# A two-layer convolution and recurrence kernel: products of ones on PE at the start, W_in's bias by products, another set-up order, W_out in six products, and hs ahead of x2 at the turn

## The chip, the core and the metric

The kernel runs on one core of a Trainium2 chip. A core has five engines with a queue each: PE (TensorE, matrix products into PSUM; the profile lists its weight loads apart, as PEld), DVE (VectorE), ACT (ScalarE), POOL (GpSimd) and SP (SyncE, which here only issues transfers). They run side by side and wait for each other on semaphores. The metric is the device time of one execution in microseconds (us).

## The reference

The input x has 16 images of 16 by 16 positions with D = 96 channels, in float32. Two layers follow each other:

```
# layer 0
p     = layernorm(x) @ w_in + b_in                    # 96 -> 192
local = depthwise 3x3 convolution of p
mixed = 0.25 * (four exponential scans of local, both ways along rows and columns) + local
x     = x + layernorm(mixed) @ w_out + b_out          # 192 -> 96
x     = x + gelu(layernorm(x) @ w1 + b1) @ w2 + b2    # 96 -> 384 -> 96
# layer 1
xn = layernorm(x);  u = xn @ Wu + bu;  g = sigmoid(xn @ Wg + bg)
h  = 0;  eight times:  h = g * (h @ A) + (1 - g) * u
x  = x + h
x  = x + gelu(layernorm(x) @ mlp_w1 + mlp_b1) @ mlp_w2 + mlp_b2
```

## The kernel before

**Tiling and phases.** Two images make a tile of 512 positions; there are TILES = 8 tiles. Phase 0 (`body0`, layer 0) runs over the tiles in a software pipeline: one call `body0(i)` of an engine works on several tiles at once. Tile n = i + 2 gets its first statistics and normalization, f = i + 1 the W_in product, c = i the convolution's taps, m = i - 1 the mixing and W_out, g = i - 2 the MLP's first product, and e = i - 3 its second. `body0` is called for i from -2 to 8; then comes `turn` (the end of phase 0 with the first recurrence of phase 1), then phase 1 (`body1`, layer 1). Each engine has its own `body0`, `turn` and `body1`, and within an engine the order of the text is the order of work. `peeled(i, k)` marks what is done in call k alone: that is where the set-up sits.

**Precision.** W_in, the MLPs' first products and the gates are made of three passes in fp32r: each operand is split into a high part and a low part, and high by high, low by high and high by low are added up. The low parts are a subtraction on POOL or DVE. The other products are float32.

**W_in.** `wi_h` and `wi_l` are the split of a folded matrix: rows 0 to 95 are (I - 1/D) diag(n1_g) w_in, and row 96 is n1_b @ w_in + b_in, which the row of ones in `xh1` (partition 96) multiplies. `setup_w_in` on PE (L918) makes it in one product (L924) of `lhs_w` (97 x 97, with a last row of zeros and a one) and `w0`, whose row 96 gets b_in by three small transfers on ACT's queue (L463 and L467); ones, zeros and the pads are written by POOL (L301 to L310). DVE makes `lhs_w` (L714, L716) and takes the product apart (L721, L723).

**The start's set-up.** On ACT, call -1 ends with `setup_on` (four scaled copies, the gains and biases of the mixed layernorm), `first_taps` of tile 0 (L562, tap 0 of both channel groups) and `normalize1` (L552); call 0 with `setup_w_out`, `setup_w1`, `setup1` (constants copied out of PSUM), `normalize1` and `first_taps` of tile 1. On PE, call 0 has `setup_w_out` (L934 to L940, which waits for ACT's four copies), the transposes (L966), `setup1` (L948 to L953, which waits for the left sides that POOL makes in `setup_lhs1`), W_in's first half `w_in_a` (L1058), `setup2` (L959), W_in's second half `w_in_b` (L1067). `w_in_b` waits for all taps of the tile before. On POOL, `setup_lhs1` and `setup_w1_low` (L343, L348) stand in call 0 behind the low part of tile 1's input (L321).

**The taps.** DVE applies taps 1 to 8 of the convolution to two groups of channels, `cA` and `cB` (L774), with the first statistics of tile n (L700, `stats`) around tap 1.

**W_out.** `mixed` is transposed on PE (L1135, L1137); ACT copies the result to `mcA` (channels 0 to 127 of four chunks of positions) and `mcB` (the other 64 channels of both images, L599 and L600); PE then multiplies each chunk with `woA` (L1153) and adds the second group with `woB0` or `woB1` (L1155), which hold the 64 rows in the upper or the lower half and zeros in the other. `w_out_bank` is one bank of PSUM with 4 x 96 columns. DVE then makes `x2` (L825) and its statistics.

**The turn.** The recurrence starts with hs (`first_h`, L845) from `th` and `nu`, which ACT makes of the gates (L630, L633). PE's `rec_step` (L1032) and DVE's `step` (L838) then alternate for seven steps, with the last tiles' MLP products (L988 for the second, L971 to L973 for the first) between them. `ln3_low(1)` (L743) makes the low part of tile 1's normalized input for phase 1; the last second MLP product of phase 0 goes into the bank that it reads, and waits for it.

Of the kernel before, what the change touches and what calls it, by code (L numbers as in the profile page):

```python
# [46 lines left out]
P = 128  # L47
# [36 lines left out]
W0_EARLY = 576  # L84
B_IN = COLS.index("b_inA")
B_IN_DMAS = 3
W1 = {"Wu": (0, 96), "Wg": (96, 192), "A": (192, 288), "m1": (288, 672), "m2": (672, 960)}
# [7 lines left out]
def peeled(i, k):  # L95

    return isinstance(i, int) and i == k
# [12 lines left out]
def build(nc, x, cols_d, rows_d, w0_d, w1_d, mix_d, ident_d, out):  # L110
# [3 lines left out]
    with ExitStack() as ctx:  # L114
# [23 lines left out]
        w1_f, m1_f, ug_f = sb("w1_f", 384), sb("m1_f", 384), sb("ug_f", 2 * D)  # L138
        lhs_w = sb("lhs_w", D + 1)

# [4 lines left out]
        woA_f, woB_f = sb("woA_f", D), sb("woB_f", D)  # L145
        woA, woB0, woB1 = sb("woA", D), sb("woB0", D), sb("woB1", D)
        a_half, lhs_ug, lhs_m1 = sb("a_half", D), sb("lhs_ug", D), sb("lhs_m1", D)
# [5 lines left out]
        def col(name, n=P):  # L153
# [31 lines left out]

            "cols_loaded", "ident_loaded", "w_in_loaded", "b_in_loaded", "rows_loaded", "w0_loaded", "w0_rest_loaded", "mix_loaded",
            "w1_loaded", "ones_set", "pads_zero", "x_rows_set", "p_zero", "lhs_ready", "lhs_psum", "wi_ready",
# [112 lines left out]
        def _(pool):  # L300
            pool.memset(ones[:, :], 1.0).then_inc(s["ones_set"], 1)  # L301
            for constant, value in ((power, -0.5), (minus, -1.0)):
                pool.memset(constant[:, :], value).then_inc(s["ones_set"], 1)
            for zeroed in (woB0, woB1):
                pool.memset(zeroed[:, :], 0.0).then_inc(s["pads_zero"], 1)
            pool.wait_ge(s["ones_set"], 3)
            for k, (row, value) in enumerate(((lhs_w[D:D + 1, 0:D], 0.0), (lhs_w[D:D + 1, D:D + 1], 1.0),
                                              (w0[D:D + 1, P + HB:3 * P - HB], 0.0))):
                pool.wait_ge(s["pads_zero"], 2 + k)
                pool.memset(row, value).then_inc(s["pads_zero"], 1)  # L310
            pool.wait_ge(s["pads_zero"], 5)
            ones_row = ones[D:D + 1, :].unsqueeze(1).broadcast_to([1, CHUNKS, P])
# [58 lines left out]
            def body0(i):  # L371
                n, f, c, m, g = i + 2, i + 1, i, i - 1, i - 2
                if tile_known(f) and not peeled(f, 0):
                    pool.wait_ge(s["x1_split"], 2 * f + 2)
                    wait(pool, s["p_psum"], 2 * f)
                    split_low(xl1, xc1, xh1).then_inc(s["x1_lo"], 1)
                if peeled(i, 0):
                    setup_lhs1()
                    setup_w1_low()
                if tile_known(g):  # L380
                    pool.wait_ge(s["x2_split"], 2 * g + 2)
                    wait(pool, s["hid_psum"], 3 * g)
                    split_low(xl2, xc2, xh2).then_inc(s["x2_lo"], 1)
                if tile_known(g):
                    add_row(x_tile(g), x2[:, :], rows[:, D:2 * D], s["x2b_ready"])
                if tile_known(n):
                    pool.wait_ge(s["var1_ready"], n + 1)
                    wait(pool, s["xn1_ready"], 4 * n)
                    inverse_std(rs1, var1, s["ln1_step"])
                if tile_known(m):  # L390

                    pool.wait_ge(s["varm_ready"], m + 1)
                    inverse_std(rsm, varm, s["lnm_step"])
                    if peeled(i, 1):
                        setup2()

                    pool.wait_ge(s["var2_ready"], m + 1)
                    minus_mean(ng2, st2, s["ln2_step"])
                    inverse_std(rs2, var2, s["ln2_step"])
                    wait(pool, s["tr2_done"], m)  # L400
                    pool.wait_ge(s["ln2_step"], 2 * m + 2)
                if tile_known(m):
                    normalize(xn2, x2, ng2, rs2, s["xn2_ready"])
                if tile_known(c):

                    pool.wait_ge(s["x_loaded"], 16 * c + 16)
                    if peeled(i, 0):
                        setup_w_out()
                        pool.wait_ge(s["brow_ready"], 1)
                    wait(pool, s["x2_ready"], 4 * c)  # L410
                    add_row(xb[:, :], x_tile(c), brow[:, :], s["xb_ready"])
# [47 lines left out]
        def _(act):  # L459
            act.dma_start(cols[:, :], cols_d).then_inc(s["cols_loaded"], 16)  # L460
            act.dma_start(ident[:, :], ident_d).then_inc(s["ident_loaded"], 16)

            act.dma_start(w0[D:D + 1, 0:P], cols_d[:, B_IN:B_IN + 1].rearrange("p k -> k p"),  # L463
                          allow_slow_non_contiguous=True)\
               .then_inc(s["b_in_loaded"], 16)
            for at, lo in ((P, 0), (3 * P - HB, HB)):
                act.dma_start(w0[D:D + 1, at:at + HB], cols_d[lo:lo + HB, B_IN + 1:B_IN + 2].rearrange("p k -> k p"),  # L467
                              allow_slow_non_contiguous=True).then_inc(s["b_in_loaded"], 16)
            act.dma_start(rows[:, :], rows_d.broadcast_to([P, 3 * D])).then_inc(s["rows_loaded"], 16)
# [34 lines left out]
            def setup1():  # L504
# [8 lines left out]
                for j in range(HJ):  # L513
                    act.activation(B[f"m1_{j}"], bank[5][:, 2 * D + 2 + j:2 * D + 3 + j], ACT.Identity,
                                   bias=col(f"m1_{j}")).then_inc(s["l1_copied"], 1)
                act.activation(ug_f[0:D, :], bank[5][0:D, 0:2 * D], ACT.Copy).then_inc(s["l1_copied"], 1)
                act.wait_ge(s["l1_psum"], 2)
                act.activation(m1_f[0:D, :], bank[4][0:D, 0:384], ACT.Copy).then_inc(s["l1_copied"], 1)
# [46 lines left out]
            def body0(i):  # L565
# [36 lines left out]
                first_w_in = peeled(i, -1)  # L602
                if first_w_in:
                    setup_on()
                    first_taps(f)
                if peeled(i, 0):
                    setup_w_out()
                    setup_w1()
                    setup1()
                if peeled(i, 1):  # L610
# [7 lines left out]
                if tile_known(g) and not is_last(g):  # L618
                    gelu0(g, (6, 7, 6), (2,))
                if not first_w_in:  # L620
                    first_taps(f)
# [70 lines left out]
        def _(dve):  # L692
# [17 lines left out]
            def setup_lhs():  # L710
# [4 lines left out]
                                  ALU.add, ALU.mult).then_inc(s["lhs_ready"], 1)  # L715
                dve.tensor_copy(lhs_w[0:D, D:D + 1], col("n1_b", D)).then_inc(s["lhs_ready"], 1)  # L716

            def setup_w_in():
# [41 lines left out]
            def body0(i):  # L760
# [18 lines left out]
                if peeled(i, -1):  # L779
                    setup_lhs()  # L780
                    setup_w_in()
                if tile_known(n):
                    dve.wait_ge(s["x_loaded"], 16 * n + 16)
                    wait(dve, s["ln1_step"], n)
                    stats(st1, var1, pairs(x_tile(n)), D, EPS0, s["bn1_step"], s["var1_ready"], n,
                          between=lambda grp: tap(1, [grp]))
                else:
                    tap(1)
# [4 lines left out]
                if peeled(i, TILES):  # L793
                    ln3_low(0)
                tap(4)
                tap(5)

# [17 lines left out]
                tap(7, [1])  # L815
                tap(8)
                if tile_known(m):
                    dve.wait_ge(s["xb_ready"], m + 1)
# [37 lines left out]
            def turn():  # L856

                first_h(0)
                for k in range(3):
                    step(0, k)  # L860
                residual3(TILES - 2, bank[7])
                step(0, 3)
                step(0, 4)
                ln3_stats(2, between=lambda h: step(0, 5, [h]))
                ln3_low(1)
                step(0, 6)
# [42 lines left out]
        def _(pe):  # L909
# [8 lines left out]
            def setup_w_in():  # L918

                pe.wait_ge(s["w_in_loaded"], 16)  # L920
                pe.wait_ge(s["b_in_loaded"], 16 * B_IN_DMAS)
                pe.wait_ge(s["pads_zero"], 5)
                pe.wait_ge(s["lhs_ready"], 2)
                pe.matmul(bank[5][0:D + 1, 0:384], lhs_w[0:D + 1, :], wc0("w_in", n=D + 1), start=True, stop=True)\  # L924
                  .then_inc(s["lhs_psum"], 1)

# [145 lines left out]
            def body0(i):  # L1072
                f, m, g, e = i + 1, i - 1, i - 2, i - 3
                if peeled(i, 1):
                    pe.wait_ge(s["wo_copied"], WO_COPIES)
                    pe.wait_ge(s["l1_copied"], L1_COPIES)
# [69 lines left out]
                if tile_known(m):  # L1146
                    pe.wait_ge(s["mc_ready"], 2 * m + 2)
                    if peeled(m, 0):
                        pe.wait_ge(s["wo_ready"], 3)
                    wait(pe, s["x2_split"], 2 * m)  # L1150
                    for k in range(CHUNKS):
                        im, a = k // 2, k % 2
                        pe.matmul(w_out_bank(m)[:, k * D:(k + 1) * D], mcA[:, k * P:(k + 1) * P], woA[:, :],  # L1153
                                  start=True, stop=False)
                        last = pe.matmul(w_out_bank(m)[:, k * D:(k + 1) * D], mcB[:, a * P:(a + 1) * P],  # L1155
                                         (woB0, woB1)[im][:, :], start=False, stop=True)
                    last.then_inc(s["wout_done"], 1)
# [172 lines left out]
```

## Time and profile before

| | us |
|---|---|
| two timed runs | 263.69 and 273.23 |
| their median | 268.46 |
| profiled execution | 266.67 |
| span of that execution in the trace | 264.8 |

All rows below come from the one profiled execution; the 1.87 us between its time and its span lie before the first and after the last instruction. Times count from the start of the span. A row's "x4" is a count of instructions; a 32-bit product appears as two instructions, each with its own weight load. Ends of matrix products are modelled and overlap the next one's start.

### The profile page before, as it was taken

Reading aid. Unit: us, or ns where it says so; the run is one execution under the profiler, and the core shown is the slowest. Engines: PE = TensorE matmul, PEld = TensorE weight load, DVE = VectorE, ACT = ScalarE, POOL = GpSimd, SP = SyncE. Lnnn points to the kernel's source line nnn. Section 1 sums busy time; section 2 is a strip of 40 time slices with the busy share of each in tenths; the row PEclk is TensorE's granted clock in tenths of the full one; section 3 lists DMA queues with packets and bytes.
Section 4 is the critical chain, followed back from the end, with each engine's and each line's share of the span. In section 5 each row is a group of like instructions: output and inputs, shape, how many; then the busy total and the mean of one; then the engine's idle time right before and its main releaser. Section 6 shows DMA issues by size and latency. Waiting matters only on the chain.

```text
span 264.8 us, 4116 instructions
## 1 busy us (share of the span) xinstructions
PE 233.9 (88%) x1374; PEld 188.0 (71%) x1374; DVE 189.2 (71%) x466; ACT 132.1 (50%) x296; POOL 125.0 (47%) x158
## 2 busy tenths in 40 slices
PE   0868875999999999998979778999999999999965
PEld 0657663787879797977758555787878787878664
DVE  5494699798989888994244567868695959585810
ACT  3453755666666674546712533626363544543342
POOL 6118349485857674747440708151615253515130
PEclk9999999999999999999968999999999999999999
DMA  5621000000000000000000000000000100010010
GB/s 167 190 77 41 2 2 0 0 1 2 0 2 1 0 4 0 0 2 0 0 2 1 0 0 0 2 0 30 5 31 0 32 0 30 0 32 1 30 32 30
DMA packets 5925, 4.99 MB, mean 19 GB/s; under 512 B 816, under 2 KB 5648, under 8 KB 5904
## 3 DMA queue, kind: packets, MB, share of 16 engines
q1 hardware_dynamic: 5168, 4.49, 5.6%
q10 hardware_dynamic: 736, 0.23, 0.4%
q8 instruction: 11, 0.18, 0.3%
q14 instruction: 10, 0.08, 0.1%
HBM read 3.15 MB, written 1.57 MB: 18 GB/s over the span
## 4 chain that ended last, share of the span: by engine, by line
PE 70%; DVE 12%; issue 7%; POOL 5%; ACT 3%; DMA 1%; ACTq 1%; DVEq 0%; POOLq 0%
PE bank L1032 9%; PE pM L988 6%; PE pM L1218 6%; PE bank L1118 6%; PE pA L1032 6%; PE bank L966 5%; PE pM L971 4%; PE pM L972 3%; PE pM L973 3%; PE bank L1153 3%; DVE st L700 2%; PE bank L1155 2%; PE pA L1058 2%; PE bank L1067 2%; POOL xl L321 2%
## 5 line engine op out<-in xcount | busy, mean ns | idle before, releaser
L324 POOL TENSOR_TENSOR rs<-var,power 128x4 f32<-128x4 f32 x32 | 32.4, 1012 | 55.2 <-DVE var L704 55.1
L774 DVE SCALAR_TENSOR_TENSOR cA<-pA,cols,cA 128x528 f32<-128x528 f32 x56 | 42.3, 755 | 0.1
L774 DVE SCALAR_TENSOR_TENSOR cB<-bank,cols,cB 128x256 f32<-128x256 f32 x64 | 30.3, 474 | 0.0
L838 DVE SCALAR_TENSOR_TENSOR q<-th,bank 96x256 f32<-96x256 f32 x48 | 20.0, 418 | 14.2 <-PE bank L1032 13.4
L321 POOL TENSOR_TENSOR xl<-xc,xh 96x512 fp32r<-96x512 f32 x15 | 19.0, 1270 | 20.2 <-ACT xh L474 20.1
L966 PE MATMUL bank<-ident,xn 128*96 128x128 f32 x128 | 20.4, 284 | 5.7 <-POOL xn L331 3.4
L1218 PEld LDWEIGHTS pM<-w,hid 128*128 128x128 f32 x192 | 24.3, 192 | 1.2
L1032 PE MATMUL pA<-q,a_half 96*96 96x256 f32 x96 | 24.8, 380 | 0.2
L1218 PE MATMUL pM<-w,hid 128*128 128x96 f32 x192 | 24.3, 272 | 0.0
L1118 PE MATMUL bank<-local,mix 128*128 128x384 f32 x64 | 22.1, 488 | 0.5 <-ACT local L572 0.5
L988 PEld LDWEIGHTS pM<-w,hid 128*128 128x128 f32 x168 | 21.9, 204 | 0.6
L988 PE MATMUL pM<-w,hid 128*128 128x96 f32 x168 | 22.2, 284 | 0.0
L966 PEld LDWEIGHTS bank<-ident,xn 128*96 128x96 f32 x128 | 14.5, 132 | 10.8 <-issue 4.6
L685 ACT ACTIVATE xh<-bank 96x512 fp32r<-96x512 f32 x8 | 4.7, 592 | 30.3 <-PE bank L966 30.3
L473 ACT ACTIVATE xc<-bank 96x512 f32<-96x512 f32 x15 | 9.2, 612 | 20.4 <-PE bank L966 20.4
L534 ACT ACTIVATE hid<-pM,bias 128x512 f32<-128x512 f32 x23 | 15.0, 691 | 8.1 <-PE pM L973 8.1
L1032 PEld LDWEIGHTS pA<-q,a_half 96*96 96x96 f32 x96 | 14.1, 163 | 4.6 <-DVE q L838 1.4
L1118 PEld LDWEIGHTS bank<-local,mix 128*128 128x128 f32 x64 | 11.5, 190 | 7.1 <-ACT local L572 0.8
L838 DVE SCALAR_TENSOR_TENSOR q<-th,pA 96x256 f32<-96x256 f32 x32 | 12.8, 414 | 4.0 <-PE pA L1032 3.3
L1153 PE MATMUL bank<-woA,mcA 128*128 128x96 f32 x64 | 12.9, 283 | 2.6 <-ACT mcB L600 2.6
L825 DVE SCALAR_TENSOR_TENSOR x<-bank,rsm,xb 128x96 f32<-128x96 f32 x32 | 7.9, 309 | 8.9 <-PE bank L1155 8.9
L671 ACT ACTIVATE hid<-pM,bias 128x512 f32<-128x512 f32 x16 | 10.9, 682 | 6.5 <-PE pM L973 6.1
(195 smaller groups left out, 582.2 us busy)
## 6 DMA issues: line engine op xcount, KB each, us to landing
x_all<-in_x SPq DMA_DIRECT2D x8, 192.0 KB, 2.4
out<-y SPq DMA_DIRECT2D x8, 192.0 KB, 2.0
w<-in_w SPq DMA_DIRECT2D x1, 480.0 KB, 3.5
w<-in_w SPq DMA_DIRECT2D x1, 336.0 KB, 4.5
mix<-in_mix SPq DMA_DIRECT2D x1, 256.0 KB, 5.0
w<-in_w SPq DMA_DIRECT2D x1, 144.0 KB, 2.9
rows<-in_rows ACTq DMA_DIRECT2D x1, 144.0 KB, 4.6
w<-in_w SPq DMA_DIRECT2D x1, 96.0 KB, 3.4
```

The source lines that it names most:

```text
L321: return pool.tensor_tensor(lo[0:D, :], v[0:D, :], hi[0:D, :].bitcast(F32), ALU.subtract)
L324: pool.tensor_tensor(rs[:, :], var[:, :], power[:, :], ALU.pow).then_inc(step, 1)
L534: act.activation(hid[:, j * TILE:(j + 1) * TILE], bank[banks[j]][:, :], ACT.Gelu, bias=B[f"b1_{j}"]).then_inc(s["gelu_done"], 1)
L671: act.activation(hid1[:, j * TILE:(j + 1) * TILE], bank[M1_BANK[j]][:, :], ACT.Gelu_apprx_tanh, bias=B[f"m1_{j}"]).then_inc(s["gelu1_done" ...
L774: dve.scalar_tensor_tensor(out=acc, in0=src, scalar=col(f"k{'AB'[grp]}{k}"), in1=acc, op0=ALU.mult, op1=ALU.add).then_inc(s["conv_step"], 1)
L838: dve.scalar_tensor_tensor(out=moved(c, k + 1)[0:D, half(h)], in0=th[c % 2][0:D, half(h)], scalar=1.0, in1=step_bank(k, h), op0=ALU.add, o ...
L966: last = pe.transpose(dst[0:D, k * P:(k + 1) * P], src[:, k * D:(k + 1) * D], ident[:, :])
L988: last = pe.matmul(psum[:, k * D:(k + 1) * D], hid[:, j * TILE + k * P:j * TILE + (k + 1) * P], wc0("w2", j * D, (j + 1) * D), start=(j == ...
L1032: pe.matmul(step_bank(k, h), a_half[0:D, :], moved(c, k)[0:D, half(h)], start=k not in (1, 3), stop=True, skip_group_check=True)\
L1118: last = pe.matmul(bank[4 + a][:, 0:384], mix[:, k * TOKENS + a * P:k * TOKENS + (a + 1) * P], local[:, k * 384:(k + 1) * 384], start=(k = ...
L1153: pe.matmul(w_out_bank(m)[:, k * D:(k + 1) * D], mcA[:, k * P:(k + 1) * P], woA[:, :], start=True, stop=False)
L1218: last = pe.matmul(bank[V_BANK][:, k * D:(k + 1) * D], hid1[:, j * TILE + k * P:j * TILE + (k + 1) * P], wc1("m2", j * D, (j + 1) * D), st ...
```

## The change

Five things are changed.

- PE gets `warm_up`: five products of 128 x 256 columns of ones, as the first thing it does, into a bank that is used only later. They wait only for POOL's first memset.
- b_in no longer goes into `w0` by transfers. Two matrices `lhs_bA` and `lhs_bB` of 97 columns, zeroed by POOL, get b_in in their last column by DVE, and three products with the identity add it to row 96 of the folded W_in. The product with `lhs_w` has 96 rows now. Three memsets of POOL go.
- The order of the set-up: on POOL, `setup_lhs1` comes in call -1 and `setup_w1_low` behind the inverse deviation of call 0; on ACT, the first taps of tile 0 come ahead of `setup_on`, and in call 0 the order is `setup1`, `setup_w_out`, first tap A of tile 1, `setup_m1` (split off `setup1`), `normalize1`, `setup_w1`, first tap B; on DVE, the first statistics of tile 2 move from around tap 1 to behind tap 4.
- W_out: `woB0` and `woB1` lie side by side in `woBB`, and two products of 192 columns take the place of four of 96. The four products with `woA` come first and wait only for `mcA`.
- The turn: `first_h(0)` moves on DVE from the beginning of `turn` to the last call of `body0`, ahead of `x2`; `ln3_low(1)` moves ahead of `ln3_stats(2)` and step 5.

The diff, cut to its core:

```
+WARM_UP = 5
...
-        lhs_w = sb("lhs_w", D + 1)
+        lhs_w, lhs_bA, lhs_bB = sb("lhs_w", D + 1), sb("lhs_bA", D + 1), sb("lhs_bB", D + 1)
...
-        woA, woB0, woB1 = sb("woA", D), sb("woB0", D), sb("woB1", D)
+        woA, woBB = sb("woA", D), sb("woBB", 2 * D)
+        woB0, woB1 = woBB[:, 0:D], woBB[:, D:2 * D]
...
@@ POOL @@
-            for zeroed in (woB0, woB1):
+            for zeroed in (lhs_bA, lhs_bB, woB0, woB1):
                 pool.memset(zeroed[:, :], 0.0).then_inc(s["pads_zero"], 1)
             pool.wait_ge(s["ones_set"], 3)
-            for k, (row, value) in enumerate(((lhs_w[D:D + 1, 0:D], 0.0), (lhs_w[D:D + 1, D:D + 1], 1.0),
-                                              (w0[D:D + 1, P + HB:3 * P - HB], 0.0))):
-                pool.wait_ge(s["pads_zero"], 2 + k)
-                pool.memset(row, value).then_inc(s["pads_zero"], 1)
-            pool.wait_ge(s["pads_zero"], 5)
+            pool.wait_ge(s["pads_zero"], 4)
...
                     split_low(xl1, xc1, xh1).then_inc(s["x1_lo"], 1)
-                if peeled(i, 0):
-                    setup_lhs1()
-                    setup_w1_low()
...
                     inverse_std(rs1, var1, s["ln1_step"])
+                if peeled(i, -1):
+                    setup_lhs1()
+                if peeled(i, 0):
+                    setup_w1_low()
@@ ACT @@
-            act.dma_start(w0[D:D + 1, 0:P], cols_d[:, B_IN:B_IN + 1].rearrange("p k -> k p"),
-                          allow_slow_non_contiguous=True)\
-               .then_inc(s["b_in_loaded"], 16)
-            for at, lo in ((P, 0), (3 * P - HB, HB)):
-                act.dma_start(w0[D:D + 1, at:at + HB], cols_d[lo:lo + HB, B_IN + 1:B_IN + 2].rearrange("p k -> k p"),
-                              allow_slow_non_contiguous=True).then_inc(s["b_in_loaded"], 16)
...
+            def setup_m1():
+
                 act.wait_ge(s["l1_psum"], 2)
                 act.activation(m1_f[0:D, :], bank[4][0:D, 0:384], ACT.Copy).then_inc(s["l1_copied"], 1)
...
                 if first_w_in:
+                    first_taps(f)
                     setup_on()
-                    first_taps(f)
                 if peeled(i, 0):
+                    setup1()
                     setup_w_out()
-                    setup_w1()
-                    setup1()
+                    first_taps(f, [0])
+                    setup_m1()
...
                     gelu0(g, (6, 7, 6), (2,))
-                if not first_w_in:
+                if peeled(i, 0):
+                    setup_w1()
+                    first_taps(f, [1])
+                elif not first_w_in:
                     first_taps(f)
@@ DVE @@
+                dve.wait_ge(s["pads_zero"], 2)
+                dve.tensor_copy(lhs_bA[:, D:D + 1], col("b_inA")).then_inc(s["lhs_ready"], 1)
+                dve.tensor_copy(lhs_bB[:, D:D + 1], col("b_inB")).then_inc(s["lhs_ready"], 1)
...
-                if tile_known(n):
+                def ln1_stats(between=lambda grp: None):
                     dve.wait_ge(s["x_loaded"], 16 * n + 16)
                     wait(dve, s["ln1_step"], n)
-                    stats(st1, var1, pairs(x_tile(n)), D, EPS0, s["bn1_step"], s["var1_ready"], n,
-                          between=lambda grp: tap(1, [grp]))
+                    stats(st1, var1, pairs(x_tile(n)), D, EPS0, s["bn1_step"], s["var1_ready"], n, between)
+
+                if tile_known(n) and not peeled(i, 0):
+                    ln1_stats(lambda grp: tap(1, [grp]))
                 else:
                     tap(1)
...
                 tap(4)
+                if peeled(i, 0):
+                    ln1_stats()
...
                 tap(8)
+                if peeled(i, TILES):
+                    first_h(0)
...
             def turn():
-                first_h(0)
...
                 step(0, 4)
+                ln3_low(1)
                 ln3_stats(2, between=lambda h: step(0, 5, [h]))
-                ln3_low(1)
@@ PE @@
                 pe.wait_ge(s["w_in_loaded"], 16)
-                pe.wait_ge(s["b_in_loaded"], 16 * B_IN_DMAS)
-                pe.wait_ge(s["pads_zero"], 5)
-                pe.wait_ge(s["lhs_ready"], 2)
-                pe.matmul(bank[5][0:D + 1, 0:384], lhs_w[0:D + 1, :], wc0("w_in", n=D + 1), start=True, stop=True)\
-                  .then_inc(s["lhs_psum"], 1)
+                pe.wait_ge(s["lhs_ready"], 4)
+                pe.matmul(bank[5][0:D + 1, 0:384], lhs_w[0:D, :], wc0("w_in", n=D), start=True, stop=True)
+                pe.matmul(bank[5][0:D + 1, 0:P], lhs_bA[:, :], ident[:, :], start=False, stop=True,
+                          skip_group_check=True)
+                pe.matmul(bank[5][0:D + 1, P:P + HB], lhs_bB[0:HB, :], ident[0:HB, 0:HB], start=False, stop=True,
+                          skip_group_check=True)
+                pe.matmul(bank[5][0:D + 1, 3 * P - HB:3 * P], lhs_bB[0:HB, :], ident[0:HB, 0:HB], start=False,
+                          stop=True, skip_group_check=True).then_inc(s["lhs_psum"], 1)
+
+            def warm_up():
+
+                pe.wait_ge(s["ones_set"], 1)
+                moving = ones[:, :].unsqueeze(1).broadcast_to([P, 2, P])
+                for _ in range(WARM_UP):
+                    pe.matmul(bank[4][:, 0:2 * P].rearrange("p (k c) -> p k c", c=P), ones[:, :], moving,
+                              start=True, stop=True)
...
+                if peeled(i, -2):
+                    warm_up()
...
-                    pe.wait_ge(s["mc_ready"], 2 * m + 2)
+                    pe.wait_ge(s["mc_ready"], 2 * m + 1)
                     if peeled(m, 0):
                         pe.wait_ge(s["wo_ready"], 3)
                     wait(pe, s["x2_split"], 2 * m)
                     for k in range(CHUNKS):
-                        im, a = k // 2, k % 2
                         pe.matmul(w_out_bank(m)[:, k * D:(k + 1) * D], mcA[:, k * P:(k + 1) * P], woA[:, :],
-                                  start=True, stop=False)
-                        last = pe.matmul(w_out_bank(m)[:, k * D:(k + 1) * D], mcB[:, a * P:(a + 1) * P],
-                                         (woB0, woB1)[im][:, :], start=False, stop=True)
+                                  start=(k == 0), stop=False, skip_group_check=True)
+                    pe.wait_ge(s["mc_ready"], 2 * m + 2)
+                    for a in range(2):
+                        pair = w_out_bank(m)[:, 0:384].rearrange("p (i a c) -> p a i c", i=2, a=2)[:, a]
+                        last = pe.matmul(pair, mcB[:, a * P:(a + 1) * P], woBB[:, :], start=False, stop=True,
+                                         skip_group_check=True)
                     last.then_inc(s["wout_done"], 1)
```

## Rows read from the trace of the kernel before

**Rows 1.** Page: busy time of each engine with its share; chain's shares.
```profile
PE 233.9 (88%) x1374; PEld 188.0 (71%) x1374; DVE 189.2 (71%) x466; ACT 132.1 (50%) x296; POOL 125.0 (47%) x158
...
PE 70%; DVE 12%; issue 7%; POOL 5%; ACT 3%; DMA 1%; ACTq 1%; DVEq 0%; POOLq 0%
```

**Rows 2.** Chain of waits in order of time, the start: start, length, what.
```profile
3.00 3.88 DMA w<-in_cols
6.97 1.57 PE bank L924 x2
...
29.38 0.47 DVE cB L774
```

**Rows 3.** Chain of waits: W_in's passes early and late, one mixing product.
```profile
10.16 1.65 PE pA L1058 x6
11.81 1.29 PE bank L1067 x6
...
65.64 0.71 PE pA L1058 x6
66.35 0.70 PE bank L1067 x6
...
71.28 2.58 PE bank L1118 x8
```

**Rows 4.** Timeline of the start: start, length, engine, line, operation [idle before <- releaser].
```profile
0.72 0.20 POOL L301 MEMSET ones<- 128x128 f32 x1 [0.29 <-POOLq L1324]
...
4.57 0.14 DVE L716 COPY lhs_w<-cols 96x1 f32<-96x1 f32 x1
...
12.76 0.63 DVE L700 BATCH_NORM_STATS2 st<-x_all 128x6 f32<-128x192 f32 x2 [1.19 <-POOL rs L324]
...
21.09 0.45 PE L948 MATMUL bank<-cols,w 96*96 96x1 f32 x2 [3.32 <-POOL lhs_m L343]
...
27.57 1.05 PE L1086 MATMUL bank<-ident,cA 128*128 128x128 f32 x4
...
28.80 0.60 PE L966 MATMUL bank<-ident,xn 128*96 128x128 f32 x4
...
43.23 0.65 PE L966 MATMUL bank<-ident,xn 128*96 128x128 f32 x4 [2.71 <-POOL xn L331]
```

**Rows 5.** Busy time by stretch: stretch, length, engines, granted clock, DMA share, GB/s.
```profile
65.50:79.00 13.50, 13.23 (x91) 11.07 (x90) 12.51 (x31) 8.90 (x19) 9.27 (x12) 1.00 0.00 1
...
134.40:134.80 0.40, 0.00 (x0) 0.00 (x0) 0.40 (x1) 0.00 (x0) 0.40 (x1) 0.70 0.00 0
...
141.00:141.40 0.40, 0.40 (x4) 0.40 (x3) 0.00 (x0) 0.00 (x0) 0.00 (x0) 0.52 0.00 0
```

**Rows 6.** Timeline around W_out of one tile in the loop, by engine.
```profile
75.95 0.38 ACT L600 ACTIVATE mcB<-bank 128x256 f32<-128x256 f32 x1
...
76.38 0.46 PE L1153 MATMUL bank<-woA,mcA 128*128 128x96 f32 x2 [0.27 <-ACT mcB L600]
...
78.19 0.48 PE L971 MATMUL pM<-xh,w_h 96*128 96x512 f32 x1
...
78.54 0.99 DVE L825 SCALAR_TENSOR_TENSOR x<-bank,rsm,xb 128x96 f32<-128x96 f32 x4 [0.76 <-PE bank L1155]
```

**Rows 7.** Timeline of the turn.
```profile
129.82 0.68 ACT L633 ACTIVATE nu<-pA,bias 96x512 f32<-96x512 f32 x1
...
132.37 0.99 DVE L825 SCALAR_TENSOR_TENSOR x<-bank,rsm,xb 128x96 f32<-128x96 f32 x4 [4.22 <-PE bank L1155]
...
135.03 1.99 PE L1032 MATMUL bank<-hs,a_half 96*96 96x256 f32 x4 [1.87 <-DVE hs L845]
...
136.07 1.62 POOL L331 TENSOR_SCALAR xn<-x,ng,rs 128x96 f32<-128x96 f32 x4 [0.18 <-POOL rs L324]
...
143.35 0.60 PE L966 MATMUL bank<-ident,xn 128*96 128x128 f32 x4
...
150.72 1.13 PE L988 MATMUL bank<-w,hid 128*128 128x96 f32 x8 [1.02 <-DVE xl L743]
```

More of the change, by code:

```diff
@@ L84 @@
 W0_EARLY = 576
-B_IN = COLS.index("b_inA")
-B_IN_DMAS = 3
+WARM_UP = 5
 W1 = {"Wu": (0, 96), "Wg": (96, 192), "A": (192, 288), "m1": (288, 672), "m2": (672, 960)}
@@ L184, in build @@
         s = {n: sem(n) for n in (
-            "cols_loaded", "ident_loaded", "w_in_loaded", "b_in_loaded", "rows_loaded", "w0_loaded", "w0_rest_loaded", "mix_loaded",
+            "cols_loaded", "ident_loaded", "w_in_loaded", "rows_loaded", "w0_loaded", "w0_rest_loaded", "mix_loaded",
             "w1_loaded", "ones_set", "pads_zero", "x_rows_set", "p_zero", "lhs_ready", "lhs_psum", "wi_ready",
```

## The prediction

> **What bounds the kernel now.** I read the page first, then the chain of waits, then the timeline of the stretches that the change touches, and last a table by stretch. PE is busy for 88% of the span and carries 70% of the chain that ended last [rows 1]. That is an average over stages with different limits. In the tile loop of phase 0 a period of 13.5 us holds 13.23 us of PE work and 12.51 of DVE work [rows 5], so PE sets the pace there, and its one recorded wait is 0.27 us before W_out [rows 6]. Phase 1 isn't touched. At the start and at the turn between the phases the chain goes through waits.
>
> The start. The chain runs through the bias transfers until 6.88 us, the W_in product, PE's set-up products, and reaches the taps of tile 1 at 29.38 [rows 2]; from there DVE's taps carry it. The same six products of L1067 take 1.29 us at 11.81 and 0.70 at 66.35 [rows 3]: PE ran at the lower of its two levels (1.2 and 2.4 GHz) at first. Four transposes still take 1.05 us at 27.57, and four at 28.80 take 0.60 [rows 4]. So the lower level lasted until about 28.6 us, though the clock column shows full speed there; the durations decide.
>
> The turn. The recurrence's first product waits 1.87 us for hs, which DVE writes behind x2 and its statistics; its input nu was there at 130.50 [rows 7]. In the pause the granted clock falls at about 134.6, and it returns at about 141.4 [rows 5].
>
> **W_in's start.** The three bias transfers go; nothing else waits on them. DVE's two new copies follow L716, each like it 0.14 us long [rows 4] and some 0.1 apart, so the left sides are ready at about 5.0. The five products of ones are ten instructions of 256 columns. L1067's six of 256, one pass each, take 1.29 us at the lower level [rows 3], 0.215 each; a 32-bit product's instruction makes two passes (L1118: 384 columns in 0.32 us at 2.4 GHz [rows 3], two cycles per column), so 0.43 each, 4.3 us from the moment ones is set, 0.92 [rows 4]. They end at about 5.3: 0.3 later than the copies, and for the rest PE was waiting anyway. POOL's memsets, two more and three fewer, stand before rows that are needed only at 8 us: nothing. The product starts at 5.3, not 6.97. At the same price its 384 columns take 1.29, and the 256 that it grows by 0.86: 5.3 + 1.29 + 0.86 = 7.45, not 8.54. PE then has had work from 1.0 to 7.4. I take it that the clock rises during the product, which then ends at 7.2. Next come four transposes (0.45), ACT's xh (0.63), DVE's xl (0.7), and the passes at 0.71 and 0.70 [rows 3]: the first half of p is there at 9.3, the second at 10.0.
>
> **The new order.** ACT now takes the first taps before the gains of W_out: 9.35 to 10.55. DVE's first tap stood behind statistics that waited 1.19 us for POOL [rows 4]; they now stand behind tap 4. It starts at 10.1, not 13.31, and tile 0 takes 8.6 us plus 0.85 for those statistics: done at 19.5, not 22. ACT's gains run to 11.75, and PE now waits for them, where they were hidden before: a new gap, 10.0 to 11.75. W_out's set-up takes about 2.2 us at the upper level (3.8 in the trace): 14.0. Transposes 14.45; ACT's splits 15.6; POOL's low part 16.9. L948 waited 3.32 us for POOL's left side, which stood behind that low part [rows 4]; it is now made at 11, so these products run 14.45 to 16.0. W_in of tile 1 ends at 17.2, ACT's copies at 18.2, its first tap A at 18.9, PE's m1 product at 18.95; then ACT's m1 copy, normalization and two copies of w1 (0.5 + 1.15 + 1.15), and tap B at 21.75 to 22.2. DVE's tap B of tile 1 starts at 22.2 instead of 29.38: 7.2 earlier. w1's low part on POOL is done at about 23, and needed only by tile 0's MLP, behind the taps of tile 1; some 5 us later than this, the queue behind it (W_out's rows, xb, the next low part) would count.
>
> Bounds. With the lower level throughout, the same list gives 28.5, a gain of 0.9: the gains and w1's copies stand in the way and nothing pays for them. With the upper level up to 10 us and the lower one after the gap it gives 26.2, a gain of 3.2. The row nearest to that gap is the 2.71 us that PE waited before 43.23: the transposes behind it take 0.65, the upper level [rows 4]. Against it speaks the turn. I take 7.2 less 0.7, for a rise a little after the product: **6.5**. The Trainium skill (TensorE: Matmul & The Clock Gate, Part 1) holds the ramp for less than 1% of a typical span; here that would be 2.6 us for the start, and a total of 253.9. The trace disagrees: the lower level lasted to 28.6 us, 11% of it [rows 4].
>
> **W_out.** The A products need only mcA. ACT begins mcB at 75.95, when mcA is done but for its last tenth, and PE is free at 76.11, so the wait of 0.27 [rows 6] goes. Eight products are 16 instructions in 1.81 us (76.38 to 78.19 [rows 6]). The four A products keep their 0.11 per instruction. The two B products are four instructions of 192 columns; 384 columns take 2.58/8 = 0.32 [rows 3], so 0.16 each, 0.65 us instead of 0.89. Together 0.51 per tile. mcB is there at 76.33, 0.6 before it is needed. For tiles 1 to 6 this shortens a loop that PE paces: 3.06. DVE's wait before x2, 0.76 [rows 6], shrinks to 0.25, so DVE is not yet the bound. Tile 7 has no wait for mcB and gains 0.24; tile 0 lies under the taps. With 0.1 off for tile 6, where DVE has phase 1's first statistics too: **3.2**. Bounds 1.3 (only the products count, and DVE takes the rest) and 4.1 (eight full tiles).
>
> The B products write two runs of 96 columns with a gap between. The Trainium skill (PSUM — Partial Sum Buffer, Specifications (TRN2)) says of PSUM that "any non-contiguous AP slows matmuls significantly". The trace says otherwise: L1058 writes runs of 16 in steps of 18, and its six instructions of 256 columns take 0.71 us [rows 3], 0.46 ns per column where a cycle of 2.4 GHz is 0.42.
>
> **The turn.** hs moves ahead of x2, into a wait of DVE of 4.22 us [rows 7]: 130.6 to 131.2. If nu came after W_out, x2 would wait behind hs; it comes 1.7 before. In the old frame, the recurrence now starts at 133.15. DVE's first step comes behind x2's statistics, at 134.0, the next two at PE's pace, and at the upper level three steps with MLP products end at 137.3. What is late next is xn2, which POOL ends at 137.4 (0.3 ahead of [rows 7]). The transposes behind it ran at 143.35 [rows 7]: 5.9 earlier, of which some 3.4 is the clock (6.8 us at half) and 1.9 the pause. Lower bound 2.5, if the clock falls anyway.
>
> The last MLP product waited 1.02 us for xl of tile 1 [rows 7], which stood behind statistics and a step. Moved ahead, xl is done some 3 us before it is needed, and the product follows the one before at 149.6 instead of 150.72: 1.1. The statistics start 0.7 later, while DVE would wait for PE's step. Sum **7.0**.
>
> **Total.** The profiled execution took 266.67 us, 264.8 of it span. 266.67 - 6.5 - 3.2 - 7.0 = **250.0**. The two timed runs were 263.69 and 273.23, median 268.46; the profiled one lies 1.8 below that median.
>
> **Rivals.** (1) The clock rises late or falls again in the gaps of the set-up. For it: in the trace the products from 6.97 on left it low until 28.6 [rows 2, 4]. The start is worth 3.2 or 0.9: 253.3 to 255.6. (2) The clock falls at the turn all the same, or once elsewhere: +3.4, 253.4. (3) The gapped outputs double the B products: 0.65 in seven tiles, 254.6; L1058 speaks against it. (4) The clock stays low into the tile loop, as the set-up's products now come with more pauses. Each microsecond of PE-bound work at the lower level costs half of itself, and a tile has 13.2. From 33 us of this on all 16.7 are gone and the kernel is slower; 10 to 30 us give 255 to 265. Against it: after 135.03, with PE busy, it was back by 141.4 [rows 5, 7].
>
> **Chances.** The forecast 0.47, rival 1 0.33, rival 2 0.08, rival 3 0.04, rival 4 0.08, of which 0.03 ends slower and 0.05 within 2%. About 2% is what a measurement of this kernel can tell from no change. So faster 0.92, the same 0.05, slower 0.03. The range goes down to 246.5 (a start of 8, W_out 4.1, a turn of 8) and up to 257, which takes in rivals 1 to 3 and leaves out most of rival 4.
>
> **What would show it.** L924's product starts near 5.3 and the last bias product ends by 7.5; the first six of L1067 take 0.70; DVE's first tap comes near 10 and tap B of tile 1 near 22; tile periods are 13.0 with no wait before W_out; the B instructions take 0.16; the turn has no wait for hs and a granted clock of 1.00; the last MLP doesn't wait for xl. It is wrong if L1058 still takes 1.65, if the wait for W_out's gains brings the clock down, or if the period stays at 13.5 with DVE never idle.

## The result and the profile after

The changed kernel takes 255.08 us (median of 11 runs, 253.91 to 258.19), the kernel before 267.57 (10 runs, 263.69 to 273.23). The ratio is 0.9588, with a 95% interval from 0.9534 to 0.9641. So it is 4.1% faster, where 250.0 had been forecast; 255.08 lies in the range from 246.5 to 257, which took in rivals 1 to 3. The profiled execution took 257.06 us, 255.2 of it span: 9.6 less than the profiled execution before, where the sum had said 16.7.

The page: PE is still the bound, and a larger share of a shorter span.

```profile
PE 234.9 (92%) x1358; PEld 188.9 (74%) x1358; DVE 189.4 (74%) x468; ACT 132.1 (52%) x296; POOL 124.4 (49%) x157
...
PE 67%; DVE 15%; ACT 5%; POOL 4%; issue 4%; DMA 4%; DVEq 0%; POOLq 0%; ACTq 0%
```

The timeline of the start (compare [rows 2, 4]):

```profile
0.97 4.28 PE L940 MATMUL bank<-ones 128*128 128x256 f32 x10 [0.97 <-POOL minus L303]
...
5.17 0.86 PE L927 MATMUL bank<-w,lhs_w 96*97 96x384 f32 x2
...
10.18 0.77 DVE L774 SCALAR_TENSOR_TENSOR cA<-pA,cols,cA 128x528 f32<-128x528 f32 x1 [0.59 <-ACT cA L555]
...
11.87 1.41 PE L950 MATMUL bank<-cols,w 96*128 96x1 f32 x6 [1.76 <-ACT woB_f L477]
...
24.00 1.06 PE L1104 MATMUL bank<-ident,cA 128*128 128x128 f32 x4
...
26.02 0.48 DVE L774 SCALAR_TENSOR_TENSOR cB<-bank,cols,cB 128x256 f32<-128x256 f32 x1 [3.36 <-ACT cB L555]
```

The W_in product starts at 5.17, not 6.97, and takes 0.86 instead of 1.57: the clock is up. DVE's first tap is at 10.18 (forecast 10.1). Then PE pauses 1.76 us for W_out's gains, and behind the pause its set-up runs at the lower level again: the transposes of L1104 take 1.06, as L1086 did at 27.57 [rows 4]. Tap B of tile 1 is at 26.02, not at 22.2. The granted clock by stretch (the third number from the end of each row; 1.00 is 2.4 GHz, 0.50 is 1.2) says the same, and shows a second fall near the end:

```profile
11.00:12.00 1.00, 0.13 (x1) 0.16 (x1) 1.00 (x3) 1.00 (x5) 0.34 (x2) 0.80 0.55 158
12.00:13.00 1.00, 1.00 (x6) 1.00 (x6) 1.00 (x4) 0.78 (x3) 0.00 (x0) 0.50 0.36 119
25.00:26.00 1.00, 0.87 (x7) 0.61 (x5) 0.00 (x0) 0.97 (x4) 0.36 (x1) 0.88 0.07 16
...
243.00:244.00 1.00, 0.00 (x0) 0.00 (x0) 0.99 (x2) 0.00 (x0) 0.35 (x1) 0.85 0.00 0
...
250.00:251.00 1.00, 1.00 (x9) 1.00 (x9) 0.00 (x0) 0.00 (x0) 0.00 (x0) 0.74 0.00 0
```

It is at half from about 11.6 to 25.2, and from 243.7 to 250.5. W_out and one period of the loop ([rows 5, 6]):

```profile
71.85 1.13 PE L1170 MATMUL bank<-woA,mcA 128*128 128x96 f32 x8
72.81 0.84 PE L1175 MATMUL bank<-woBB,mcB 128*128 128x192 f32 x4
73.36 0.53 PE L987 MATMUL pM<-xh,w_h 96*128 96x512 f32 x1
```
```profile
64.98:77.96 12.98, 12.98 (x87) 10.82 (x87) 12.49 (x31) 8.92 (x20) 9.25 (x14) 1.00 0.01 2
```

PE has no recorded wait left in the period of 12.98. W_out takes 1.51 us, and its four gapped instructions of 192 columns 0.55. The turn and the tail ([rows 7]):

```profile
124.35 0.69 DVE L851 SCALAR_TENSOR_TENSOR hs<-th,nu 96x512 f32<-96x512 f32 x1 [2.40 <-ACT nu L630]
...
126.80 1.02 PE L1048 MATMUL bank<-hs,a_half 96*96 96x256 f32 x4
...
131.99 0.60 PE L982 MATMUL bank<-ident,xn 128*96 128x128 f32 x4
...
138.19 1.03 PE L1004 MATMUL bank<-w,hid 128*128 128x96 f32 x8
...
244.22 0.79 PE L987 MATMUL pM<-xh,m_h 96*128 96x512 f32 x1 [1.34 <-DVE xl L750]
...
248.22 3.92 PE L1238 MATMUL pM<-w,hid 128*128 128x96 f32 x24
```

The recurrence starts without a wait, at full clock, and the last MLP of phase 0 without one for xl. In the last pause the clock falls, and the last product takes 3.92 us where it took 2.81 before.

**Where the time came from.** The same events in the two timelines, and how much earlier each comes:

| event | before | after | earlier | gained in the piece | forecast |
|---|---|---|---|---|---|
| tap B of tile 1 | 29.38 | 26.02 | 3.36 | start 3.36 | 6.5 |
| x2 of tile 7 | 132.37 | 125.99 | 6.38 | W_out 3.02 | 3.2 |
| transposes of xn2 of tile 7 | 143.35 | 131.99 | 11.36 | turn 4.98 | 5.9 |
| last MLP of phase 0 | 150.72 | 138.19 | 12.53 | xl 1.17 | 1.1 |
| phase 1's first recurrence product | 157.35 | 144.73 | 12.62 | 0.09 | 0 |
| end of PE's work | 261.74 | 252.14 | 9.60 | tail -3.02 | 0 |

### The profile page after: what moved, and what is told of

It reads as the page before. It is cut to its first block, busy times and chain, and to the rows that moved or that the text cites. A ratio compares the mean times of both kernels' runs of the same rounds, so it can differ in the third digit from the quotient of the medians.

```text
span 255.2 us, 4080 instructions
## 1 busy us (share of the span) xinstructions
PE 234.9 (92%) x1358; PEld 188.9 (74%) x1358; DVE 189.4 (74%) x468; ACT 132.1 (52%) x296; POOL 124.4 (49%) x157
## 3 DMA queue, kind: packets, MB, share of 16 engines
HBM read 3.15 MB, written 1.57 MB: 19 GB/s over the span
## 4 chain that ended last, share of the span: by engine, by line
PE 67%; DVE 15%; ACT 5%; POOL 4%; issue 4%; DMA 4%; DVEq 0%; POOLq 0%; ACTq 0%
PE bank L1048 9%; PE pM L1238 7%; PE pA L1048 6%; PE pM L1004 5%; PE bank L1136 5%; PE bank L982 5%; PE pM L987 5%; PE pM L988 4%; DMA x_all<-in_x 4%; PE pM L989 4%; DVE cA L774 3%; DVE st L697 3%; DVE cB L774 2%; PE bank L1170 2%; DVE xl L743 1%
## 5 line engine op out<-in xcount | busy, mean ns | idle before, releaser
L327 POOL TENSOR_SCALAR xn<-x,ng,rs 128x96 f32<-128x96 f32 x32 | 13.2, 424 | 1.3 <-POOL rs L320 1.2
L331 POOL TENSOR_TENSOR x4b<-x,rows 128x384 f32<-128x384 f32 x8 | 8.0, 1006 | 11.7 <-DVE y L902 11.7
## 6 DMA issues: line engine op xcount, KB each, us to landing
mix<-in_mix SPq DMA_DIRECT2D x1, 256.0 KB, 4.4
```

The costliest lines, as they stand in the source:

```text
L327: pool.tensor_scalar(xn[:, k * D:(k + 1) * D], v[:, k * D:(k + 1) * D], ng[:, k:k + 1], rs[:, k:k + 1], ALU.add, ALU.mult).then_inc(ready, 1)
```

## The experiments

**Why the start gave 3.4 and not 6.5.** The theory is the one of rival 1: the pause for the gains brings the clock down. Its rivals are that the sparse set-up does it, pause or not, and that ACT's order sets tap B. In two kernels the pause goes, once by order and once by products that nobody reads:

```
 a_on_first                      a_fill
-    first_taps(f)                def setup_w_out():          # PE
     setup_on()                  +    fill(4)                 # four products of ones, as in warm_up
+    first_taps(f)                    pe.wait_ge(s["w0_loaded"], 16)
```

> The changed kernel with one line moved back: on ACT the gains of W_out (setup_on) come ahead of the first taps of tile 0 again. In the changed kernel PE pauses 1.76 us for these gains at 10.1 us, the granted clock falls to 0.50 at 11.6 and stays there to 25.9. ACT is idle for 1.32 us ahead of the first tap, and the four copies take 1.2, so tap A of tile 0 should not come later. Theory 1, the pause brings the clock down: without it the clock stays at 1.00 through the set-up, tap B of tile 1 starts near 22.3 instead of 26.02, and the total is some 3.7 us below the changed kernel's (about 251.4 against 255.1). Theory 2, the set-up's sparse products bring it down, pause or not: it falls shortly after, PE only starts the set-up 1.9 us earlier, tap B near 24.2, about 253.2. Theory 3, ACT's order sets tap B and PE's clock doesn't matter: tap B stays at 26, no change.

> The changed kernel with four more products of ones on PE ahead of its wait for the gains, so that the pause of 1.76 us is filled with some 1.7 us of products that nobody reads. Nothing else moves. Theory 1 (the pause brings the clock down): the clock stays at 1.00, W_out's set-up products take some 2.2 us instead of 3.8, tap B of tile 1 starts near 22.5, total about 251.5. Theory 2 (the sparse products do it): the clock falls a little later, tap B between 25 and 26, total about 254.5. Theory 3 (ACT's order): no change.

Measured: 253.26 us for the first, 250.93 for the second; against the kernel before, measured beside them at 267.61, ratios of 0.9467 (0.9443 to 0.9492) and 0.9392 (0.9357 to 0.9427). The start in the timelines of a_on_first, then of a_fill:

```profile
10.62 0.73 PE L950 MATMUL bank<-cols,w 96*128 96x1 f32 x6
...
22.53 0.48 DVE L774 SCALAR_TENSOR_TENSOR cB<-bank,cols,cB 128x256 f32<-128x256 f32 x1 [1.12 <-ACT cB L555]
```
```profile
9.78 1.89 PE L944 MATMUL bank<-ones 128*128 128x256 f32 x8
11.71 0.80 PE L955 MATMUL bank<-cols,w 96*128 96x1 f32 x6
...
22.47 0.48 DVE L774 SCALAR_TENSOR_TENSOR cB<-bank,cols,cB 128x256 f32<-128x256 f32 x1 [1.90 <-ACT cB L555]
```

In both, the set-up behind the gains runs at the upper level (its six products take 0.73 and 0.80 us, against 1.41) and tap B comes at 22.5, where theory 1 had put it; theory 3, by which PE's clock would not matter, falls. The second kernel starts the set-up no earlier than the changed one (11.71 against 11.87), so it is the clock alone that gives 3.5 us there; the median is 4.2 lower. But theory 1 also said that the clock would stay at 1.00, and it did not. It fell later in both, in a_fill from about 17.5 to 24.3, in a_on_first from 16.8 to 23.7. It fell in a_fill_p too, a kernel further down with the same products of ones in the pause. Its row stands behind those of a_fill:

```profile
17.00:18.00 1.00, 0.76 (x3) 0.54 (x4) 1.00 (x3) 1.00 (x6) 1.00 (x2) 0.74 0.51 165
...
24.00:25.00 1.00, 1.00 (x4) 0.62 (x3) 1.00 (x3) 0.38 (x1) 0.84 (x3) 0.84 0.02 8
```
```profile
14.00:15.00 1.00, 1.00 (x11) 1.00 (x10) 0.97 (x5) 0.46 (x1) 0.00 (x0) 0.85 0.34 110
```

In all four traces that reach the pause with the clock up (the changed kernel, a_hs_back, a_low_back, a_tail) it falls in the pause or just behind it, at 10.7 to 12.2; in all six without the pause (these two, a_full, a_fill_w1, a_fill_p, a_best) it falls at 14.7 to 17.8. In a_fill_p it fell at 14.7, with no wait of PE on record since 7.95. So the pause accounts for the early fall and its 3.5 us, but theory 2 is not refuted: something else at the start also brings the clock down, only later than theory 2 had it. Whether that is the sparse products isn't shown.

The first kernel gains the same at the start but only 1.8 in the median: in its profiled execution the clock falls again, at 37.3 and at 242.1.

**What the products of ones are worth.** One kernel takes the warm-up out of the changed one, the other puts it alone into the kernel before.

```
 a_no_warm                       b_warm (on the kernel before)
-    if peeled(i, -2):           +    if peeled(i, -2):
-        warm_up()               +        warm_up()
```

> The changed kernel without the five products of ones. The W_in product can then start at 5.0 us, at the lower level. If the ones are what raises the clock at 5.2: the first passes L1074 start near 9.2 instead of 8.18, tap B of tile 1 comes near 28.5 instead of 26.02, total about 257.6. Rival, they do nothing, since the clock is low from 11.6 on either way and the set-up is what counts: tap B near 26.3, total within 0.5 us of the changed kernel's.

> The kernel before with the five products of ones alone; the bias still comes by three transfers, so PE pauses from 5.2 to 6.97. If the clock is up at 5.2 and lasts over that pause: the W_in product takes 0.9 instead of 1.57, the first passes start near 9.3 instead of 10.16, and tap B of tile 1 near 28.5 instead of 29.38 or earlier, 1 to 4 us in all, the more the longer the clock stays up. Rival, the pause loses the clock again: nothing, within 0.5 us of the kernel before.

Measured: a_no_warm 259.3 us, 0.9695 of the kernel before (0.962 to 0.977), 4.2 slower than the changed kernel; b_warm 265.62, 0.9928 (0.9892 to 0.9964), so 0.7% lower, less than the 2% from which on a change counts as one here. Their timelines, a_no_warm first:

```profile
9.85 0.80 PE L1074 MATMUL pA<-xh,wi_h 97*128 97x256 f32 x2 [0.76 <-ACT xh L574]
...
28.70 0.48 DVE L774 SCALAR_TENSOR_TENSOR cB<-bank,cols,cB 128x256 f32<-128x256 f32 x1 [3.36 <-ACT cB L555]
```
```profile
6.91 0.86 PE L925 MATMUL bank<-w,lhs_w 97*97 97x384 f32 x2 [1.30 <-issue]
...
9.45 0.63 PE L1067 MATMUL pA<-xh,wi_l 97*128 97x256 f32 x2
...
28.06 0.47 DVE L775 SCALAR_TENSOR_TENSOR cB<-bank,cols,cB 128x256 f32<-128x256 f32 x1
```

Without the ones tap B comes at 28.70; the low bound of the prediction was 28.5. So the reordering and the bias products alone bring 0.7 us at the start, and the ones 2.7 more. In the kernel before they raise the clock for the product (0.86), but it is gone by 9.45 (0.63 is the lower level), and 1.3 us remain.

**W_out alone**, in the kernel before (both hunks of the diff that name `woBB`, and the two waits):

> The kernel before with W_out in six products and the earlier start on mcA alone. If PE paces the loop and gaps in PSUM cost nothing: no wait before W_out, 1.5 us for it instead of 1.81, a period of 12.98 instead of 13.5, total 3.2 us below the kernel before (264.4 against 267.6). If gapped outputs slow the products down: the B instructions take 0.27 or more and the gain is 1.5 or less. If DVE becomes the bound: its wait before x2 is gone and the period stays above 13.2.

Measured: 264.1 us, 0.9859 (0.9775 to 0.9943), 2.65 below the kernel before, measured beside it at 266.75, where 3.2 were expected; the time by itself leaves open whether the gain reaches 2%, and the reading rests on the trace. A period of its loop, and the products:

```profile
65.50:78.48 12.98, 12.98 (x86) 10.82 (x86) 12.48 (x31) 8.90 (x20) 9.25 (x12) 1.00 0.01 1
```
```profile
77.17 0.84 PE L1158 MATMUL bank<-woBB,mcB 128*128 128x192 f32 x4
77.71 0.53 PE L972 MATMUL pM<-xh,w_h 96*128 96x512 f32 x1
```

The period is 12.98, and four gapped instructions take 0.54 us, 0.135 each. PE paces the loop; gaps cost nothing here.

**The turn.** The two moves of DVE are undone one at a time:

```
 a_hs_back                       a_low_back
-    first_h(0)   # in body0     -    ln3_low(1)
+    first_h(0)   # in turn           ln3_stats(2, between=lambda h: step(0, 5, [h]))
                                 +    ln3_low(1)
```

> The changed kernel with hs back at the beginning of the turn, behind x2 and its statistics on DVE. The first product of the recurrence should wait 1.8 us for hs again. If the pause costs only itself: the transposes of xn2 come some 1 to 2.5 us later against the recurrence of the changed kernel (there 5.2 us lie between the first recurrence product at 126.80 and those transposes at 131.99), total about 257. If it brings the clock down as in the kernel before: 5.9 us later, total about 261. The share of executions in which it falls isn't known.

> The changed kernel with xl of tile 1 (ln3_low) back behind the statistics and step 5. If that wait was on the path: the last MLP product of phase 0 (L1004 into a single bank) waits about 1.0 us for xl again, and phase 1 starts 1.1 us later against the product before it; total 1.1 us more than the changed kernel, if the clock does the same. Rival, the product would wait for something else anyway: no wait for xl, or a shift below 0.3 us.

Measured: a_hs_back 256.34 us as the median of four, 256.0 without its longest execution of 262.01 (0.9598, 0.9541 to 0.9654), and a_low_back 260.23 (0.9846, 0.9777 to 0.9915). By its time a_hs_back can't be told from the changed kernel (0.9588). The timelines of the turn, a_hs_back first:

```profile
127.41 0.39 PE L988 MATMUL pM<-xh,w_l 96*128 96x512 f32 x1
129.47 1.07 PE L1047 MATMUL bank<-hs,a_half 96*96 96x256 f32 x4 [1.67 <-DVE hs L849]
...
134.71 0.60 PE L981 MATMUL bank<-ident,xn 128*96 128x128 f32 x4
```
```profile
138.64 0.39 PE L989 MATMUL bank<-xh,w_l 96*128 96x512 f32 x1
140.04 1.13 PE L1004 MATMUL bank<-w,hid 128*128 128x96 f32 x8 [1.01 <-DVE xl L743]
```

The profile of a_hs_back is that of the execution of 262.01, with the clock at half from 12.2 to 25.8, at 39.5 for 3.4 us and from 148.7 to 162.4; the turn lies outside these. The wait for hs is back, but here the clock stays at 1.00 in it. From the last pass before the turn to the transposes it is 7.30 us (127.41 to 134.71) against 5.42 in the changed kernel (126.57 to 131.99): by this trace the move itself is worth 1.9 us. The other 3 of the 4.98 came from a fall of the clock that the profiled execution before had and others didn't have: some took 263.5 to 263.7 us with a mean clock of 1.000. The wait for xl costs 1.16 (140.04 - 138.64 against 138.19 - 137.95), as forecast. That a_low_back is 5 us slower in all isn't this wait: its clock was also at half at 39.3 for 3.4 us, from 148.5 to 151.9 and from 247.5 to 254.3, and its mean over an execution was 0.945 to 0.954.

**The tail**, with products of ones in the last pause:

```
+    if peeled(i, TILES):   # body1 of PE, behind the last m2(2)
+        fill(3)
```

> The changed kernel with three products of ones on PE, 1.3 us, in its pause of 1.34 us ahead of the last tile's MLP; nobody reads them. In the changed kernel's profiled execution the clock fell to 0.50 at 243.15, in that pause, and the last MLP took 7.9 us (244.22 to 252.1) instead of 5.0 in the kernel before: 3 us. If the pause is what brings the clock down there: it stays at 1.00 to the end of PE's work, and the median falls by as much as the executions with the fall weigh, 0.5 to 2 us (to 253 to 254.6). Rival, the clock falls there for another reason (the load of the stretch before): no change.

Measured: 254.03 us, 0.9525 (0.9477 to 0.9573), all four executions between 253.9 and 255. The tail's timeline:

```profile
242.53 1.49 PE L945 MATMUL bank<-ones 128*128 128x256 f32 x6
244.04 0.50 PE L992 MATMUL pM<-xh,m_h 96*128 96x512 f32 x1
...
246.24 2.81 PE L1243 MATMUL pM<-w,hid 128*128 128x96 f32 x24
```

The clock holds and the last product takes 2.81 us. In the four executions nothing fell there; since it doesn't fall there in every execution of the changed kernel either (one of 252.0 us span has a mean clock of 0.973, which the fall at the start uses up alone), four are not enough to call it shown.

**A faster version.** What remained was ACT's copies of w1 ahead of tap B, and pauses in which the clock falls now and then.

> The changed kernel with the gains ahead of the first taps again, and products of ones in PE's three longest pauses that are left: five (2.2 us) ahead of W_in's second half of tile 1, six (2.6 us) ahead of the first transposes of xn2, three (1.3 us) ahead of the last MLP. If all of what was missed at the start and the tail is the clock: it stays at 1.00 from 5 us on, tap B of tile 1 near 22.0, the end near 248, total about 249, with little spread. Rival, the products of ones delay the work behind them by as much as they save: about 251 to 253.

> The kernel a_fill (four products of ones ahead of the wait for the gains) with ACT's two copies of w1 behind tap B of tile 1 instead of ahead of it. In a_fill DVE stood still for 1.90 us before that tap, while ACT did the copies from 20.85 to 21.92; PE's half of W_in ended near 21.0. If ACT's order sets tap B once the clock holds: tap B starts near 21.4 instead of 22.47, the total is 1.0 lower than a_fill's (about 250). w1's low part on POOL then comes 0.5 later, which should be hidden. Rival, POOL's queue behind that low part (W_out's rows, xb, the next low part) is on the path: no gain.

> a_fill with products of ones in two more pauses of PE: two (0.9 us) ahead of the first recurrence product of phase 1 (pause 1.17) and three (1.3 us) ahead of the last MLP (pause 1.34). If these are the pauses in which the clock still falls in some executions: the clock stays at 1.00 there, the median is that of a_fill or up to 1 us lower, with less spread. Rival, the clock falls at other pauses instead (the 2.7 us before the first transposes of xn2 above all), and nothing is gained.

> Both edits together, a_fill_w1 and a_fill_p: if they add up, about 249.5; it should be the fastest of all.

Measured: a_full 251.96 us (0.945, 0.9392 to 0.9509); beside a kernel before of 265.01, a_fill_w1 252.3 (0.9568), a_fill_p 250.96 (0.9508), a_best 250.37 (0.9478, 0.9412 to 0.9544). These last three comparisons are on record as unclear; beside them the kernel before took 263.48 to 270.66. In a_full the clock fell at 16.9, much as in a_on_first, just ahead of its five products, which then took 3.57 us, mostly at the lower level, and held up W_in's second half: tap B came at 22.71, not at 22.0, and the total is the one of the rival. With the copies moved, tap B came at 22.01 in a_fill_w1 and at 21.57 in a_best. Against a_fill's 22.47 that is 0.5 and 0.9 earlier, not 1.1, but the clock must be alike for that comparison. In a_fill_w1 it fell at 15.0; in a_fill_p, with the copies in the old place and a fall at 14.7, tap B came at 23.36, 1.35 later. In a_best it fell at 17.8, in a_fill at 17.5: 0.9 earlier. So ACT's order does set tap B in part. Filling the two late pauses gained nothing measurable over a_fill. The fastest are a_fill (250.93, measured earlier) and a_best, some 4 to 5 us below the changed kernel; which of the two is better isn't settled.

## Why the prediction was right in direction and range, and where it was off

- **The W_in product.** Right: 5.17 for the start (5.3), and the clock rose in time; the first tap at 10.18 (10.1).
- **The step that failed** is "I take 7.2 less 0.7" for the start. The pause of 10.0 to 11.75 that the new order opens was seen (it was 1.76 us, at 10.1 to 11.87), but I took the pause of 2.71 us before 43.23 as its nearest row, in which the clock held. That row was one execution: the same pause stands in 13 of the 14 traces, and in five of them the transposes behind it run at the lower level. Here the clock fell, at 11.6, which the prediction itself had named as a sign of being wrong. The case with the lower level behind the gap had been worked out as tap B at 26.2 and a gain of 3.2; measured are 26.02 and 3.36. That was rival 1, at 0.33, and the median, 255.08, lies in its 253.3 to 255.6. The experiments show the cause: with the pause filled, tap B is at 22.47, where the forecast had 22.2. That these two are so close is in part luck, as the forecast had the upper level throughout, and in a_fill the clock still fell at 17.5.
- **W_out.** The mechanism and nearly the size: 3.02 for 3.2. The B instructions take 0.14, not 0.16, and the six products 1.51 us (forecast 1.54).
- **The turn.** Right in kind, 6.2 for 7.0. The mis-sized term is "three steps with MLP products end at 137.3": a step is four instructions in 0.87 us, so three steps and three MLP products take 5.2 from 133.18 and end at 138.4 in the old frame. PE itself was late next, not xn2. Of the 4.98 measured only 1.9 belong to the move, as forecast. The rest is the fall of the clock, which the sum took for a cost of the old order; a_hs_back has the old order and no such fall at the turn.
- **The tail** was left out of the sum. Rival 2, a fall of the clock elsewhere, came there and took 3.0 us in the profiled execution.
- The profiled execution thus adds up: 3.36 + 3.02 + 6.24 - 3.02 = 9.60. The median is 2 us better than that execution.
- The Trainium skill's rule that the ramp is worth less than 1% of a typical span (TensorE: Matmul & The Clock Gate, Part 1) doesn't hold here: a_no_warm and a_fill differ in products of ones alone, and tap B lies 6.2 us apart in them (28.70 and 22.47), 2.4% of the span; the medians lie 8.4 apart, 3%. The Trainium skill's rule that non-contiguous access slows matmuls significantly in PSUM (PSUM — Partial Sum Buffer, Specifications (TRN2)) doesn't hold here either: runs of 96 columns take 0.135 us for 192 columns in b_wout, and runs of 16 take 0.118 for 256 [rows 3].

## What to carry to other kernels

When a change moves waiting work behind a newly fast stage, price the new pause twice: for its length, and for the clock of everything behind it. A pause that costs 1.8 us by the timeline cost 3.5 more here through the clock, and four products that nobody reads took these 3.5 back, though the clock still fell later. A pause through which the clock held in one execution is no evidence that it will hold in the next. A stall in one profiled execution that drags the clock down is not a fixed cost of the code: compare the mean clock of several executions before it goes into a sum.

## What the runs showed of the hardware that was not expected

The length of a pause alone does not say whether the clock falls. It fell in pauses of 1.76 us (11.6 in the changed kernel), 1.87 (134.6 before) and 1.34 (243.7); it held through the 2.71 us before 43.23 [rows 4], and through the 1.67 us of a_hs_back. In a_fill_w1 it fell in the pause ahead of the first transposes of xn2 (the normalized input of the MLP), which the kernel before got through:

```profile
35.88 1.09 PE L987 MATMUL bank<-ident,xn 128*96 128x128 f32 x4 [2.72 <-POOL xn L327]
```

Against 0.65 for these transposes in [rows 4], they take 1.09. The same pause, of 2.6 to 2.7 us, stands in all traces but a_full's: they take 1.09 behind it in five (a_no_warm, b_wout, a_hs_back, a_low_back, a_fill_w1) and 0.64 or 0.65 in eight. Nor does a fall need a pause just ahead of it: in a_on_first the clock fell at 37.3, with PE busy for 0.9 us since that pause, and in a_fill_p at 14.7, in the middle of the set-up. The kernel before ran several times in 263.5 to 263.7 us with a mean clock of 1.000 in the records, and in 266.3 with 0.985: the same code, with and without a fall. The lower level at the very start does not appear in that mean, as no row of the clock column shows it.
